# The dense experts' first products in three fp16 passes, with scales made on the chip

### What does this kernel compute?

```python
mu = jnp.mean(x, axis=-1, keepdims=True)
var = jnp.mean((x - mu) ** 2, axis=-1, keepdims=True)
h = (x - mu) / jnp.sqrt(var + 1e-05) * ln_g + ln_b
gw = jax.nn.softmax(jnp.einsum('btd,ed->bte', h, w_moe_gate), axis=-1)
hid = jax.nn.silu(jnp.einsum('btd,efd->btef', h, w1) + b1)
eo = jnp.einsum('btef,edf->bted', hid, w2) + b2
ffn = jnp.einsum('bte,bted->btd', gw, eo)
return x + ffn
```

### What was edited?

Each first product is made in three fp16 passes: low weights with high tokens, high weights with high tokens, and high weights with low tokens. Both operands are brought into fp16's range by a scale. VectorE finds a bound of each (the largest weight of a partition; a bound of the normalized tokens from `ln_g` and `ln_b`), TensorE sums the bounds over the partitions with a matrix of ones, and the reciprocals are the scales. ScalarE makes the high weights, GpSimd scales the weights in place and makes the low ones, all of it at the end of `mixer0`. In `experts0` GpSimd makes the high and low tokens of each chunk, 512 columns each; Silu and the gates' exponential undo the scales. The high and low weights take the space of `keep["xT"]`, the tokens' parts that of `w1`, and `hT` that of `xeT`. The diff is cut to its changed lines.

```diff
@@ -33,6 +33,7 @@
 X_NORM = 1.001 * D ** 0.5
+H_UNIT = 2.0 ** -11
@@ -216,7 +217,7 @@
         s_x, s_w, s_v = [sem(f"x_loaded{c}") for c in range(NC)], sem("w0_loaded"), sem("dve_step0")
-        s_later = sem("later_loaded")
+        s_later, s_scaled = sem("later_loaded"), sem("w1_scaled")
         s_ln, s_sqrt, s_norm = sem("ln_var0"), sem("ln_sqrt0"), sem("ln_ready0")
@@ -235,6 +236,10 @@
         L = DEN[:, 2 * TPC * MH:2 * TPC * MH + NT * RE]
+        BOUND = DEN[:, 2 * TPC * MH + NT * RE:2 * TPC * MH + NT * RE + 2]
+        parts, tops, scales = t0["parts"], t0["tops"], t0["scales"]
+        w1_all = t0["w1"][:].rearrange("p n d -> p (n d)")
+        w1_high, w1_low = keep["xT"][:, 0:T].bitcast(F16)[:, 0:T], keep["xT"][:, 0:T].bitcast(F16)[:, T:2 * T]
         order = [("T", c) for c in range(NC)]
@@ -390,7 +395,7 @@
                     if c == NC - 1:
-                        pe.wait_ge(s_rd, 2)
+                        pe.wait_ge(s_rd, 4)
                     for i in range(TPC):
@@ -401,8 +406,12 @@
                 for i in range(NT):
-                    ins = pe.matmul(L[:, i * RE:(i + 1) * RE], xnT[:, 2 + i * P:2 + (i + 1) * P], wg[:], start=True, stop=True)
-                ins.then_inc(s_rl, 1)
+                    pe.matmul(L[:, i * RE:(i + 1) * RE], xnT[:, 2 + i * P:2 + (i + 1) * P], wg[:], start=True, stop=True)
+
+            def bounds_summed():
+
+                pe.wait_ge(s_rd, 1)
+                pe.matmul(BOUND, keep["ones"][:], parts[:, 0:2], start=True, stop=True).then_inc(s_rl, 1)
@@ -430,6 +439,8 @@
                     route_logits()
+                elif u == UNITS - 1:
+                    bounds_summed()
             at_beats(beat)
@@ -504,10 +515,13 @@
                 if u == UNITS:
-                    act.wait_ge(s_rd, 1)
+                    act.wait_ge(s_rd, 3)
                     act.activation(rexp, rdiff, ACT.Exp).then_inc(s_re, 1)
+                elif u == UNITS + 1:
+                    act.wait_ge(s_ln, 2)
+                    act.activation(w1_high, w1_all, ACT.Copy, scale=scales[:, 0:1]).then_inc(s_sqrt, 1)
                 elif u == UNITS + 5:
-                    act.wait_ge(s_ln, 2)
+                    act.wait_ge(s_ln, 3)
                     act.activation(std[:, 0:EARLY], vare[:, 0:EARLY], ACT.Sqrt).then_inc(s_sqrt, 1)
@@ -555,6 +569,13 @@
             at_beats(beat)
+            pool.wait_ge(s_sqrt, 2)
+            pool.tensor_scalar(w1_all, w1_all, scales[:, 0:1], None, ALU.mult).then_inc(s_scaled, 1)
+            pool.wait_ge(s_scaled, 1)
+            pool.tensor_tensor(w1_low, w1_all, w1_high, ALU.subtract)
+            for k, v in ((2, t0["ln_g"]), (3, t0["ln_b"])):
+                pool.tensor_scalar(scales[:, k:k + 1], v[:], scales[:, 1:2], None, ALU.mult)
+            pool.tensor_tensor(scales[:, 4:5], tops[:, 0:1], tops[:, 1:2], ALU.mult)
@@ -653,15 +674,27 @@
+            def bound_parts():
+
+                dve.wait_ge(s_later, LATER_LOADS)
+                dve.tensor_reduce(parts[:, 0:1], w1_all, AX_X, ALU.max, apply_absolute_value=True)
+                step(dve.tensor_scalar(tops[:, 0:1], t0["ln_g"][:], X_NORM, None, ALU.mult))
+                dve.scalar_tensor_tensor(tops[:, 0:1], t0["ln_g"][:], -X_NORM, tops[:, 0:1], ALU.mult, ALU.max)
+                step(dve.scalar_tensor_tensor(tops[:, 1:2], t0["ln_b"][:], -1.0, t0["ln_b"][:], ALU.mult, ALU.max))
+                step(dve.tensor_tensor(parts[:, 1:2], tops[:, 0:1], tops[:, 1:2], ALU.add))
+                dve.tensor_scalar(parts[:, 0:2], parts[:, 0:2], H_UNIT, None, ALU.mult).then_inc(s_rd, 1)
+
             def route_top():
...
                 dve.wait_ge(s_later, LATER_LOADS)
+                dve.tensor_scalar(tops[:, 0:2], BOUND, 1e-30, None, ALU.max).then_inc(s_rd, 1)
                 step(dve.tensor_reduce(rmax, logits, AX_X, ALU.max))
...
                 dve.tensor_tensor(cand, logits, bc(rmax, RE), ALU.is_ge).then_inc(s_rd, 1)
-                dve.wait_ge(s_rd, 2)
+                dve.reciprocal(scales[:, 0:2], tops[:, 0:2]).then_inc(s_ln, 1)
+                dve.wait_ge(s_rd, 4)
                 step(dve.tensor_tensor(cand, cand, rank_order[:].unsqueeze(1).to_broadcast([P, NT, RE]), ALU.mult))
@@ -698,7 +731,7 @@
                 first = slice(0, EARLY)
-                dve.wait_ge(s_sqrt, 2)
+                dve.wait_ge(s_sqrt, 3)
                 step(dve.reciprocal(rstd[:, first], std[:, first]))
@@ -716,6 +749,8 @@
                     prefix(u)
+                if u == UNITS - 2:
+                    bound_parts()
                 if going:
@@ -756,10 +791,13 @@
         vare, std, newt = (sb(n + "0b", [P, NT]) for n in ("vare", "std", "newt"))
-        lng, lnb, w_mg, w1, b1, w2, b2, wg, rank_order, below = (
-            t0[n] for n in ("ln_g", "ln_b", "w_mg", "w1", "b1", "w2", "b2", "wg", "rank_order", "below"))
-
-        hT = keep["xT"]
+        w_mg, w1, b1, w2, b2, wg, rank_order, below = (
+            t0[n] for n in ("w_mg", "w1", "b1", "w2", "b2", "wg", "rank_order", "below"))
+
+        scales, tops = t0["scales"], t0["tops"]
+        lng, lnb = scales[:, 2:3], scales[:, 3:4]
+        w1_parts = keep["xT"][:, 0:T].bitcast(F16).rearrange("p (k n d) -> p k n d", k=2, d=P)
+        h_parts = w1[:].rearrange("p n d -> p (n d)").bitcast(F16).rearrange("p (k t) -> p k t", k=2)
         hid = sb("hid0", [P, 2, HB, CW])
@@ -770,6 +808,7 @@
         xeT, yeT = sb("xeT", [P, SLOT_ROWS]), sb("yeT", [P, SLOT_ROWS])
+        hT = xeT
@@ -795,7 +834,7 @@
         s_ga, s_sg, s_m, s_end = sem("gathered"), sem("gates0b"), sem("s_times_g"), sem("x1_done")
-        s_blank = sem("rows_blank")
+        s_hl = sem("h_parts_made")
         s_angle, s_ln1, s_root1 = sem("angles_loaded"), sem("ln_var1"), sem("ln_sqrt1")
@@ -865,8 +904,13 @@
         def _(pool):
-            pool.wait_ge(s_hT, 2)
-            pool.memset(zero[:], 0.0).then_inc(s_zero, 1)
+            for c in range(NC):
+                pool.wait_ge(s_hT, c + 1)
+                pool.tensor_copy(h_parts[:, 0, span(c)], hT[:, span(c)]).then_inc(s_hl, 1)
+                pool.wait_ge(s_hl, 2 * c + 1)
+                pool.tensor_tensor(h_parts[:, 1, span(c)], hT[:, span(c)], h_parts[:, 0, span(c)], ALU.subtract).then_inc(s_hl, 1)
+                if c == 0:
+                    pool.memset(zero[:], 0.0).then_inc(s_zero, 1)
             pool.tensor_copy(y_tok[:], xn_tok[:]).then_inc(s_y, 1)
@@ -974,8 +1018,11 @@
                     if hb == 0:
-                        pe.wait_ge(s_hT, c + 1)
-                    pe.matmul(H[k % 2][:], w1[:, e * HB + hb, :], hT[:, span(c)], start=True, stop=True).then_inc(s_h, 1)
+                        pe.wait_ge(s_hl, 2 * c + 2)
+                    m = e * HB + hb
+                    pe.matmul(H[k % 2][:], w1_parts[:, 1, m, :], h_parts[:, 0, span(c)], start=True, stop=False)
+                    pe.matmul(H[k % 2][:], w1_parts[:, 0, m, :], h_parts[:, 0, span(c)], start=False, stop=False)
+                    pe.matmul(H[k % 2][:], w1_parts[:, 0, m, :], h_parts[:, 1, span(c)], start=False, stop=True).then_inc(s_h, 1)
                     route_rows(ROWS[hb])
@@ -1110,7 +1157,8 @@
             for _ in range(4):
-                pe.matmul(H[0][:], w1[:, 0, :], hT[:, span(0)], start=True, stop=True)
+                for k in range(4):
+                    pe.matmul(H[0][:], w1_parts[:, 0, k, :], h_parts[:, 0, span(0)], start=True, stop=True)
@@ -1122,8 +1170,8 @@
             act.activation(std[:, EARLY:], vare[:, EARLY:], ACT.Sqrt).then_inc(s_sqrt, 1)
-            out(("HT", 0), hT[:, span(0)], bank(("HT", 0))[:], s_hT, 1, ACT.Identity, bias=lnb[:, 0:1], scale=lng[:, 0:1])
-            act.wait_ge(s_blank, 1)
+            out(("HT", 0), hT[:, span(0)], bank(("HT", 0))[:], s_hT, 1, ACT.Identity, bias=lnb, scale=lng)
+            act.wait_ge(s_hn, 1)
             for c in range(NC):
@@ -1137,13 +1185,14 @@
                     act.activation(hid[:, n % 2, hb, :], H[k % 2][:], ACT.Silu,
-                                   bias=b1[:, e * HB + hb:e * HB + hb + 1]).then_inc(s_hid, 1)
+                                   bias=b1[:, e * HB + hb:e * HB + hb + 1], scale=scales[:, 4:5]).then_inc(s_hid, 1)
...
             act.wait_ge(s_gd, 1)
-            act.activation(gexp[:], gdiff[:], ACT.Exp).then_inc(s_ge, 1)
+            act.activation(gexp[:], gdiff[:], ACT.Exp, scale=tops[:, 1:2]).then_inc(s_ge, 1)
             def routed():
+                act.wait_ge(s_hl, 2 * NC)
                 for c in range(XC):
@@ -1251,7 +1300,7 @@
             dve.memset(ohT[:], 0.0)
-            dve.memset(mvT[:], 0.0).then_inc(s_blank, 1)
+            dve.memset(mvT[:], 0.0)
             h_tiles(TPC, EARLY)
@@ -1265,7 +1314,7 @@
                 dve.wait_ge(s_g, number[k] + 1)
-                dve.tensor_scalar(hT[:, span(c)], bank(k)[:], lng[:, 0:1], lnb[:, 0:1], ALU.mult, ALU.add).then_inc(s_hT, 1)
+                dve.tensor_scalar(hT[:, span(c)], bank(k)[:], lng, lnb, ALU.mult, ALU.add).then_inc(s_hT, 1)
```

(3 more changed lines are left out.)

### Where does the old version spend its time?

One profiled execution on the slowest core, in us unless ns is written; L12 is line 12 of the kernel. 1 busy time (PEld: TensorE's weight loads), 2 busy tenths in 40 slices (PEclk: granted clock), 3 DMA queues, 4 the chain that ended last, 5 costly groups with the idle time before them and its releaser, 6 DMA issues.

```text
span 1206.8 us, 31299 instructions
## 1 busy us (share of the span) xinstructions
PE 1151.6 (95%) x11867; PEld 756.6 (63%) x11874; DVE 811.9 (67%) x2028; ACT 680.6 (56%) x1374; POOL 820.5 (68%) x1095
## 2 busy tenths in 40 slices
PE   4899899999969999999999999999999999999997
PEld 2354566678736566666766666766676666676665
DVE  3778778613575886686687578668657767866552
ACT  2534343246325566666666656666666665665665
POOL 0778200222344887888798797888889879788895
PEclk9999999999989999999999999999999999999998
DMA  8200110022023410302222030130213204023001
GB/s 322 120 1 1 35 45 1 14 66 90 25 49 65 111 28 20 86 14 45 46 54 46 19 79 12 38 85 15 46 25 76 45 4 88 10 46 77 6 2 36
DMA packets 74754, 60.10 MB, mean 50 GB/s; under 512 B 38951, under 2 KB 69163, under 8 KB 73517
## 3 DMA queue, kind: packets, MB, share of 16 engines
q1 hardware_dynamic: 73580, 56.02, 18.8%
q0 software_dynamic: 1024, 2.09, 0.6%
HBM read 19.70 MB, written 4.72 MB: 20 GB/s over the span
## 4 chain that ended last, share of the span: by engine, by line
PE 67%; ACT 2%; DVE 1%; issue 1%; DVEq 0%
PE S L1892 10%; PE S L1893 10%; PE S L1894 10%; PE A L1882 9%; PE O L1906 6%; PE O L1907 5%; PE O L1904 5%; PE M L1873 3%; PE M L1850 2%; PE M L1852 2%; PE M L1851 2%; PE M L1867 1%; PE M L1860 1%; PE M L1858 1%; PE M L1859 1%
## 5 line engine op out<-in xcount | busy, mean ns | idle before, releaser
L1634 POOL TENSOR_TENSOR plow<-prob 128x512 f16<-128x512 f32 (+3 forms) x640 | 589.4, 932 | 93.9 <-ACT prob L2108 70.2
L2108 ACT ACTIVATE prob<-S,keep_sigma 128x512 f32<-128x512 f32 (+3 forms) x640 | 396.1, 626 | 264.5 <-PE S L1894 261.5
L2209 DVE CUSTOM_DVE_ANT_0 junk<-A,mask_rows,part 128x512 bf16<-128x512 f32 (+3 forms) x384 | 248.9, 648 | 98.5 <-PE A L1882 77.1
L1904 PE MATMUL O<-V,prob 128*128 128x65 f16 x2176 | 232.7, 193 | 0.2 <-POOL plow L1634 0.2
L1906 PE MATMUL O<-V,prob 128*128 128x64 f16 x2176 | 232.5, 194 | 0.0
L1907 PE MATMUL O<-V,plow 128*128 128x65 f16 x2176 | 231.6, 192 | 0.0
L1892 PE MATMUL S<-rows 97*128 97x512 f16 (+3 forms) x640 | 223.1, 349 | 3.8 <-ACT prob L2108 3.5
L1882 PE MATMUL A<-rows 96*128 96x512 f16 (+3 forms) x640 | 221.0, 346 | 1.3 <-DVE part L2209 1.0
L1893 PE MATMUL S<-rows 96*128 96x512 f16 (+3 forms) x640 | 222.3, 347 | 0.0
L1894 PE MATMUL S<-rows 96*128 96x512 f16 (+3 forms) x640 | 220.7, 345 | 0.0
L1904 PEld LDWEIGHTS O<-V,prob 128*128 128x128 bf16 x2176 | 203.0, 97 | 23.5 <-POOL plow L1634 0.3
(11 more groups left out here) (366 smaller groups left out, 1858.3 us busy)
## 6 DMA issues: line engine op xcount, KB each, us to landing
rows<-stage_rows SPq DMA_DIRECT2D x64, 256.0 KB, 3.4
V<-stage_v SPq DMA_DIRECT2D x16, 516.0 KB, 4.6
W<-in_W SPq DMA_DIRECT2D x2, 2048.0 KB
shifted<-turned SPq DMA_DIRECT2D x32, 128.0 KB, 2.3
rows<-stage_pos SPq DMA_DIRECT2D x64, 64.0 KB, 3.1
w<-in_w SPq DMA_DIRECT2D x2, 1024.0 KB
xe_rows<-zero SPq DMA_DIRECT2D x1, 1280.0 KB, 6.0
ye_rows<-xe SPq DMA_DIRECT2D x5, 256.0 KB, 3.3
```

Of the source, the lines that this page charges most:

```text
L1634: pool.tensor_tensor(plow[:, k % PB, 0:w], full, full.bitcast(BF16).rearrange("p (q e) -> p q e", e=2)[:, :, 1], ALU.subtract).then_inc(s_ ...
L1904: pe.matmul(both, high[:, cs, 1], vh[h][:, j, 0:HS + 1], start=(j == 0 and s == 0), stop=False, skip_group_check=True)
L2108: act.activation(prob[:, k % PB, 0:w], S[k % 2][:, 0:w], ACT.Exp, scale=sigma[:, 2 * p + h:2 * p + h + 1]).then_inc(s_exp, 1)
L2209: dve.tensor_tensor_reduce(junk[:, g % 2, 0:w], A[g % 2][:, 0:w], add, -1.0, before, ALU.add, ALU.min, out).then_inc(s_max, 1)
```

### How long did it take before?

| what | value |
|---|---|
| time, median of 3 runs | 1209.81 us (1209.54 to 1210.27) |
| profiled execution, its time | 1208.82 us |
| profiled execution, its span | 1206.8 us |
| TensorE busy over the span | 1151.6 us (95%) |
| VectorE, ScalarE, GpSimd busy | 811.9, 680.6, 820.5 us |
| first products (L978), records | 128, 592 ns each (median), from 153.0 to 325.1 us |
| second products (L990), one record | 275 ns (median) |
| VectorE's addition of L1373, at 323.82 us | 0.69 us |
| granted TensorE clock, mean | 0.993 of full speed |

### What did the forecast say?

The prediction took TensorE to set the pace where the change acts: 4 to 4.5 plus 4.5 to 5 us saved, less 1, about 8; less 2.5 for preparation, about 5.5 us gained, hence 1204.5 us, range 1200.5 to 1209.5.

### Faster or slower?

About level: a run takes 0.48% more time than it did.

The change made the kernel slower: 1215.38 us (median of 11 runs, 1214.76 to 1219.41) against 1209.81 us before (median of 11, 1208.39 to 1213.28). The ratio is 1.0048, with a 95% interval of 1.0034 to 1.0061, so the loss is small but clear of the noise. The profiled execution of the changed kernel took 1214.8 us with a span of 1213.1 us, 6.3 us more than before's 1206.8 us.

The account below looks back on a forecast made before the run.

Parts of the forecast that it names:

- TensorE sets the pace in the dense experts: Dense experts' 64 first products: three fp16 passes about 0.65 us against fp32's 0.86, 13 us less at most.
- The last eight groups save only 0.5 us each: Groups without routing: two PSUM banks make product 2 wait for ScalarE's read of product 0; 4 to 4.5 us saved.
- The eight routing groups save 4.5 to 5 us: First eight groups: routing products fill the gaps, VectorE is busy 8.44 of 10 us; 0.6 us saved per group.
- The routed tokens' return costs 1 us: Routed tokens' read, issued at 254.45 and taken by TensorE at 261.56 us: little slack, 1 us taken off the gain.
- The last groups' saving counts in full: Last eight groups: their 4 to 4.5 us entered the gain of about 8 us with no deduction at the end.
- The preparation costs 2.5 us in all: First attention's end: VectorE's maximum, 0.7 us left over, and VectorE perhaps held by GpSimd's passes; 2.5 us in all.
- The strongest way to the other side: GpSimd's passes end after the barrier, hold VectorE; TensorE's clock falls; routing groups gain nothing: about 1213 us; slower had 0.08.

### Why was the prediction wrong?

I forecast 1204.5 us, faster, and the kernel took 1215.38 us, slower than before and outside the range of 1200.5 to 1209.5. **The main cause: two of GpSimd's instructions, 5.47 and 4.07 us long, hold VectorE in the last part of the first attention, which is on the path.** Two casts of 16 columns grow from 0.17 to 4.88 and 3.92 us. With the passes cut to 16 of 2048 columns, all else kept, the casts are short again and the kernel takes 1204.73 us, 10.65 us less than with the whole change and less than before it (ratio 0.9959, 0.9943 to 0.9976).

- *TensorE sets the pace in the dense experts, and three fp16 passes take 0.65 us where fp32 takes 0.86.* Right: 0.65 us measured.
- *The last eight groups save only 0.5 us each, because the third product waits for ScalarE.* Right, and a little low: a group's four products went from 3.62 to 3.02 us, 4.9 us in the eight groups. The Silu itself became 0.09 us longer (median 687 to 777 ns) with its scale in memory. The Trainium skill, "ScalarE: Activation LUTs", section "What ACT_TABLE_LOAD costs", says that each operand read from a pointer adds some 93 ns; the trace agrees.
- *The eight routing groups save 4.5 to 5 us, since VectorE is nearly the limit.* Right in kind, too high: 3.5 us from the first product to the scatter. TensorE has 5.9 us less work there and idles 2.4 us more, 1.4 of them for VectorE's counting and 0.5 for ScalarE.
- *The routed tokens' return costs 1 us.* It cost about 2.5: TensorE now waits 1.9 us for their read, and behind the wait, where its clock was low (0.64 from 272 to 276 us, 1.00 before), the way to the routed experts' second products became 0.5 us longer.
- *The last groups' saving counts in full.* Some of it did not: from the last two groups' second products to the second attention 17.44 us became 18.06. VectorE's additions, norms and sums set the end there: from its additions at 322.06 us (328.72 after) it works almost without a break until the barrier, and from there to the second attention it is 24.3 us in both kernels. In all the dense experts gave 5.35 us (193.37 to 188.02), where I had 8: 3.5 and 4.9, less 2.5 and 0.6.
- *The preparation costs 2.5 us in all, the hold of VectorE by GpSimd's passes included.* This is the step that failed. It cost 11.2 us at the first product: 8.46 for the two held casts, 1.59 for the clock that fell while TensorE waited 9.4 us for them (with idle products in the wait the first product starts that much earlier; the kernel took 1213.84 us), and about 1.2 for what is left, the bounds and the chain from VectorE's maximum over TensorE's sum to the scales. I had seen a VectorE addition stretched from 0.69 to 2.27 us beside a GpSimd pass of 2.21 us, and put a small price on it. In the pairs traced here it is a wait for the whole rest of GpSimd's instruction, for a cast of 16 columns as for an addition of 512: that addition began at 341.07 us, GpSimd's pass ended at 342.79, and 0.55 us later the addition ended. The row before the change held this already. Two passes of 9.5 us in all, in a stretch where VectorE works without a break, cost 8.46 us.

The strongest way to the other side that I named, at 1213 us, happened in part: VectorE was held and the clock fell. Its other conditions did not come: GpSimd's passes ended at 144.93 us, some ten us ahead of the end of the stage, so they delayed it through VectorE and not through the barrier, and the routing groups did gain, 3.5 us. I gave slower a chance of 0.08. The sum from the traces: 0.78 us of the profiled execution's delay was there ahead of the change, 11.24 from the preparation, less 5.35, is 6.67 us; the next stage began 6.67 us later. That is for one execution of each; the medians are 5.57 us apart.

The kernel with nearly no passes took 1204.73 us, beside my 1204.5. That does not bear the sum out, it is luck: without the held casts the preparation cost 1.2 us where I had 2.5 for all of it, and the experts gave 5.35 where I had 8.

The preparation's delay does not fade later. With the preparation and fp32 products the dense experts took 193.19 us, as before the change, and the kernel 1221.65 us.

The Trainium skill, "SBUF — State Buffer", section "Who interferes with whom", states the rule: VectorE's second pair of ports is GpSimd's only one, taken as an exclusive lock for an instruction; casts, copies and scalar operations in a two-port mode want it, additions with two SBUF inputs want its reading side, reductions never. The traces agree: both casts end within 0.05 us of GpSimd's instruction, and the reduction, nearly all of it during the pass, keeps its 0.36 us. By this rule the held time follows from what remains of GpSimd's instruction, and the prediction could have had it.

Cutting the passes into 16 pieces each removed the long holds (casts of 0.20 and 0.19 us), but not the cost: the passes grew from 9.54 to 16.05 us, the barrier waited for GpSimd until 150.66 us, and TensorE's clock fell in the wait. The kernel took 1213.18 us. So in that place the passes cost time both ways tried. Fewer and longer pieces, or another place for the passes, were not tried; the 1204.73 us with nearly no passes are about the least that either could reach.

### What carries over to other kernels?

When work goes to GpSimd beside a busy VectorE, price each of its instructions as a possible stop of VectorE for the rest of its length, and count VectorE's smallest instructions too: here two casts of 16 columns were stopped, while a reciprocal and a reduction beside the same pass were not. A timeline with one such pair shows it, if one compares the two ends and not only the durations. Short pieces free VectorE, but each of GpSimd's cost 0.13 us more than its share of the whole pass (the subtractions, VectorE idle) or 0.28 us more (the multiplications, VectorE at work), and GpSimd became the last at the barrier. A wait on the path can cost more than its length: TensorE's clock was low behind waits of 9.4, of 6.8 and of 1.9 us. A saving inside a stage (5.35 us here) is to be weighed against the delay of the stage's start by its preparation, added up on the engine that is last there.

### What was not expected of the hardware?

- A very small instruction can be held long: a cast of 16 columns took 4.7 us more than alone. The operation on two SBUF operands that stood between the casts (0.17 us) got in at 140.84 us, as GpSimd went from one instruction (until 140.78) to the next (from 140.86).
- GpSimd's multiplication of 2048 fp32 columns by a column of scalars, in place, took 5.47 us, its subtraction into fp16 4.07 us, its plain copy of as many columns 1.89 us. In pieces of 128 columns the first took 0.62 us each and the second 0.43 (medians).
- After 9.4 us of idling TensorE ran its next 512-column fp32 product in 2.07 instead of 1.12 us, and was at full speed again for the three products at 152.40 us (2.74 us for their six records, as before).
- Behind only 1.9 us of idling for the routed tokens, and two short waits, the clock was low again: 0.64 from 272 to 276 us, and eight records of 160 columns took 2.09 us there where they took 1.25. A wait of 1.6 us in the same place of the kernel before left it at 1.00.
